# Masks of nine tiles on ScalarE, slot numbers in PSUM, and new orders on three engines of a graph-attention kernel

**Trace summary.** One profiled execution on the slowest core, in us unless ns is written; L12 is line 12 of the kernel. 1 busy time (PEld: TensorE's weight loads), 2 busy tenths in 40 slices (PEclk: granted clock), 3 DMA queues, 4 the chain that ended last, 5 costly groups with the idle time before them and its releaser, 6 DMA issues.

```text
span 175.4 us, 2345 instructions
## 1 busy us (share of the span) xinstructions
PE 148.8 (85%) x808; PEld 110.7 (63%) x808; DVE 114.2 (65%) x267; ACT 56.6 (32%) x104; POOL 100.0 (57%) x95
## 2 busy tenths in 40 slices
PE   6999799999989649899999999999999999642200
PEld 2578588887768437677878778777778584241000
DVE  2485699639995876978996777868294504265700
ACT  3333242035745145042232342333131323505000
POOL 4777887887777777778787878777003000200020
PEclk9999999999999997999999999999999999998555
DMA  5999999999999996838421111112012501300010
GB/s 130 285 323 340 347 355 378 402 398 396 413 395 369 409 330 212 257 117 259 176 90 65 60 62 60 64 60 101 20 64 80 187 32 60 124 2 2 4 60 0
DMA packets 18611, 32.85 MB, mean 187 GB/s; under 512 B 3874, under 2 KB 9634, under 8 KB 17060
## 3 DMA queue, kind: packets, MB, share of 16 engines
q1 hardware_dynamic: 13300, 27.35, 45.1%
q10 hardware_dynamic: 2448, 4.22, 6.5%
q0 software_dynamic: 2848, 1.10, 3.1%
HBM read 23.99 MB, written 8.67 MB: 186 GB/s over the span
## 4 chain that ended last, share of the span: by engine, by line
PE 48%; DVE 20%; POOL 13%; issue 7%; DMA 6%; ACT 2%; POOLq 1%; DVEq 0%
PE main L992 19%; PE main L993 18%; POOL adjv L322 13%; DMA adjv<-adj,idx 4%; DVE xs L578 3%; DVE stats L582 3%; DVE m L545 2%; PE e L1066 2%; PE e L1057 2%; DVE folds L552 2%; DMA ed_in<-edges 2%; DVE folds L619 2%; PE e L1071 2%; PE e L1085 1%; PE e L1014 1%
## 5 line engine op out<-in xcount | busy, mean ns | idle before, releaser
L322 POOL DMA_INDIRECT adjv<-adj,idx x79 | 94.4, 1195 | 25.7 <-issue 23.8
L992 PE MATMUL main<-xh,m 128*128 128x512 f32 x256 | 103.8, 406 | 1.0 <-DVE m L533 1.0
L993 PE MATMUL main<-xl,m 128*128 128x512 f32 x256 | 100.8, 394 | 0.0
L992 PEld LDWEIGHTS main<-xh,m 128*128 128x128 f32 x256 | 48.6, 190 | 13.1 <-issue 3.5
L993 PEld LDWEIGHTS main<-xl,m 128*128 128x128 f32 x256 | 48.7, 190 | 9.4
L578 DVE SCALAR_TENSOR_TENSOR xs<-main,wrow,xs 128x512 f32<-128x512 f32 x12 | 9.0, 751 | 23.6 <-ACT stage L390 23.6
L411 ACT ACTIVATE xs<-xs,sh,rs 128x512 f32<-128x512 f32 x16 | 13.1, 816 | 15.9 <-DVE sh L590 15.9
L390 ACT ACTIVATE stage<-main 128x512 f32<-128x512 f32 x16 | 9.5, 593 | 26.2 <-PE main L993 26.2
L545 DVE TENSOR_SCALAR m<-a 128x2048 fp32r<-128x2048 f32 x12 | 14.7, 1227 | 2.5 <-DMA a<-adj_blocks 2.5
L383 ACT ACTIVATE xh<-xs 128x512 fp32r<-128x512 f32 (+1 forms) x11 | 9.1, 827 | 17.4 <-DMA xs<-x 17.4
L552 DVE TENSOR_TENSOR folds<-m 128x1024 bf16<-128x1024 f32 x12 | 14.6, 1218 | 0.0
(11 more groups left out here) (138 smaller groups left out, 103.0 us busy)
## 6 DMA issues: line engine op xcount, KB each, us to landing
a<-adj_blocks SPq DMA_DIRECT2D x12, 1024.0 KB, 11.8
prod_rows<-stage ACTq DMA_DIRECT2D x16, 257.0 KB, 4.8
out<-xs SPq DMA_DIRECT2D x16, 256.0 KB
xs<-x SPq DMA_DIRECT2D x5, 512.0 KB, 9.5
a<-adj_blocks SPq DMA_DIRECT2D x5, 512.0 KB, 10.2
xs<-x SPq DMA_DIRECT2D x6, 256.0 KB, 5.1
a<-adj_blocks SPq DMA_DIRECT2D x6, 256.0 KB, 5.3
adjv<-adj,idx POOLq DMA_INDIRECT x79, 5.8
```

The lines of the kernel that those rows point to most:

```text
L322: g.indirect_dma_start(adjv[:, c:c + 1], None, flat, bass.IndirectOffsetOnAxis(idx[:, c:c + 1].bitcast(u32), 0)).then_inc(adj_lot[lot], 16)
L992: mm(main[:, t % 4, :], mask, xh[:, k, :], start=(k == 0), stop=False)
L993: last = mm(main[:, t % 4, :], mask, xl[:, k, :], start=False, stop=(k == T - 1))
```

**Starting point.**

- median of three runs: 178.46 us
- profiled execution: 177.38 us, span 175.4 us
- PE busy: 148.8 us (85%)
- DVE busy: 114.2 us (65%)
- ACT busy: 56.6 us (32%)
- POOL busy: 100.0 us (57%)
- longest wait of PE: 5.1 us in 3 waits of `counts` (L1014) for `halves` (L552), the longest 4.1 us
- query starts, on PE: 145.09 us
- last edge gather, on POOL: 121.58 us

**Computes.**

```python
q = (x[sub] @ Wq.T + bq).reshape(-1, 8, 64)
k = (x[obj] @ Wk.T + bk).reshape(-1, 8, 64)
att = ((q * k).sum(-1) / 8).T
scores = zeros((8, n, n)).at[:, sub, obj].set(att)
scores = where(adj == 0, -inf, scores)       # 0 where adj is 1 and no edge lies
scores = scores.at[:, diag, diag].set(1e-7)
attn = softmax(scores, axis=2)
y = x + (attn.sum(axis=0) / 8) @ x
out = layernorm(y)
```

**Patch.** ScalarE makes the masks of tiles 7 to 15 by two activations each, |a - 1| in place and then relu(1 - 3e38 |a - 1|); VectorE keeps those of tiles 4 to 6. The one-hots compare with a copy of the slot numbers in a PSUM bank in place of the tile in SBUF. The lists of VectorE and ScalarE and TensorE's table are reordered. Some semaphores are merged.

```diff
+    BY_ACT = 7
+        numbers = e1[:, 3 * P:4 * P]
+        def wait_mask(eng, t):
+            if t < BY_ACT:
+                eng.wait_ge(sem.masks_made, NR + t - FIRST + 1)
+            else:
+                eng.wait_ge(sem.act_masks, t - BY_ACT + 1)
...
+            def mask(t):
+                act.wait_ge(a_tile[t % TS], 16 * ((t - FIRST) // TS + 1))
+                act.wait_ge(sem.const_vector, 6)
+                copy(a[:, t % RING, :], a[:, t % RING, :], ACT.Abs, bias=minus[:, 0:1]).then_inc(sem.mask_gap, 1)
+                act.wait_ge(sem.mask_gap, t - BY_ACT + 1)
+                copy(mask_of(t), a[:, t % RING, :], ACT.Relu, scale=-BIG, bias=ones_f[:, 0:1]).then_inc(sem.act_masks, 1)
...
-            for t in range(STAGES):
-                keep_raw(t)
-            for t in range(STAGES):
-                save(t)
-                scale_x(t)
+            keep_raw(0)
+            mask(7)
+            keep_raw(1)
+            save(0)
+            scale_x(0)
+            scale_x(1)
+            scale_x(2)
+            keep_raw(2)
+            deviation(0)
+            mask(8)
...
+            save(14)
+            deviation(14)
             turned_sub(one, 0)
+            keep_raw(15)
             turned_obj(one, 0)
...
-                slot_onehots(one, 0, slot_no[:, :], LOTS[n])
+                slot_onehots(one, 0, numbers, LOTS[n])
...
+            v.tensor_copy(numbers, slot_no[:, :]).then_inc(sem.const_vector, 1)
             mask(4)
             mask(5)
-            lot_scan(0)
             base_rows(0)
+            mask(6)
             halves(4)
+            halves(5)
             y_row(0)
             y_stats(0)
-            halves(5)
+            halves(6)
             y_row(1)
+            y_row(2)
+            halves(7)
             y_stats(1)
+            lot_scan(0)
             y_scale(0)
-            mask(6)
+            halves(8)
+            y_stats(2)
+            dve.wait_ge(sem.const_vector, 7)
+            lot_ranks(0)
...
+            lot_ranks(4)
             y_row(12)
             y_stats(12)
+            slot_ids(one, 0)
...
-                (6, 10): [lambda: counts(7)], (6, 14): [lambda: compact(one, 0, LOTS[0])],
-                (13, 7): [lambda: prefix(3)], (13, 14): [lambda: compact(one, 0, LOTS[3])],
-                (14, 8): [lambda: prefix(4)], (14, 13): [lambda: compact(one, 0, LOTS[4])],
-                (15, 3): [fast_ids], (15, 7): [fast_biases], (15, 9): [fast_turn],
+                (5, 13): [lambda: prefix(0)], (6, 1): [lambda: counts(7)],
+                (8, 1): [lambda: compact(one, 0, LOTS[0])],
+                (12, 14): [lambda: prefix(3)], (13, 9): [lambda: compact(one, 0, LOTS[3])],
+                (13, 14): [lambda: prefix(4)], (14, 3): [lambda: compact(one, 0, LOTS[4]), lambda: counts(14)],
+                (14, 5): [lambda: counts(15)],
+                (15, 10): [lambda: fast_ids()],
+                (15, 16): [lambda: fast_turn(), lambda: fast_biases()],
```

More of the change, by code:

```diff
@@ L63, in graph_attention_norm @@
             edges_in edge_tail edge_pad diag_in weights_in biases_in adj_lot0 adj_lot1 adj_lot2 adj_lot3 adj_lot4
-            x_high x_low masks_made halves products raw_copied raw_marked raw_saved0 raw_saved1 raw_saved2 out_done
-            edge_index edge_split edge_values edge_distinct const_vector const_pool const_eye base_exp
-            diag_flag diag_gain live scan totals prefix prefix_copied live_count ranks
+            x_high x_low masks_made mask_gap act_masks halves products raw_copied raw_marked raw_saved0 raw_saved1 raw_saved2 out_done
+            edge_index edge_parts edge_values const_vector const_pool const_eye base_exp
+            diag_gain live scan totals prefix prefix_copied live_count ranks
             counts counts_copied counts_kept base_den base_weight base_shift base_ready
@@ L141, in graph_attention_norm @@
         dsc = sb("dsc", [P, 1], f32)
+        minus = sb("minus", [P, 1], f32)
         slot = sb("slot", [P, 5], f32)
@@ L219, in graph_attention_norm @@
         LAST_LATE = T - RING + 2
-        ROUND_MASKS = NR
         main = pb("main", [P, 4, H])
         e0, e1, e2, e3 = [pb(f"e{i}", [P, H]) for i in range(4)]
+        numbers = e1[:, 3 * P:4 * P]
         def count_bank(n):
             return [e2, e3][n % 2]
+        def wait_mask(eng, t):
[3 more added lines that the diff above has]
+                eng.wait_ge(sem.act_masks, t - BY_ACT + 1)
         def set_of(t):
@@ L263, in load @@
                 if t >= FIRST + TS:
-                    sp.wait_ge(sem.masks_made, NR + t - TS - 3)
+                    wait_mask(sp, t - TS)
                 if t >= RING:
@@ L436, in fix_deviation @@
                 copy(fsd[:, :], fmv[:, 1:2], ACT.Sqrt, bias=eps[:, 0:1]).then_inc(s.y_std, 1)
-            for t in range(STAGES):
-                keep_raw(t)
-            for t in range(STAGES):
-                save(t)
-                scale_x(t)
+            keep_raw(0)
[8 more added lines that the diff above has]
+            mask(8)
             scale_x(3)
-            for t in range(2):
-                deviation(t)
-                normalise(t)
+            save(1)
@@ L447, in _ @@
             keep_raw(3)
+            deviation(1)
+            normalise(0)
+            mask(9)
+            save(2)
             save(3)
[L449 to L458, removed]
+            mask(10)
+            normalise(1)
+            keep_raw(4)
@@ new lines, in _ @@
+            deviation(2)
+            keep_raw(5)
+            scale_x(4)
+            scale_x(5)
+            deviation(3)
+            scale_x(6)
+            save(4)
+            save(5)
+            scale_x(7)
+            keep_raw(6)
+            normalise(2)
+            normalise(3)
+            save(6)
+            keep_raw(7)
+            mask(11)
+            deviation(4)
+            mask(12)
+            mask(13)
+            scale_x(8)
+            keep_raw(8)
+            deviation(5)
@@ new lines, in _ @@
+            normalise(4)
+            scale_x(9)
+            normalise(5)
+            deviation(6)
+            keep_raw(9)
+            normalise(6)
+            save(7)
+            save(8)
+            keep_raw(10)
+            mask(14)
+            deviation(7)
+            normalise(7)
+            scale_x(10)
+            deviation(8)
+            scale_x(11)
+            normalise(8)
+            deviation(9)
+            keep_raw(11)
+            save(9)
+            mask(15)
+            keep_raw(12)
@@ new lines, in _ @@
+            scale_x(12)
+            normalise(9)
+            scale_x(13)
+            deviation(10)
+            save(10)
+            deviation(11)
+            keep_raw(13)
+            save(11)
+            scale_x(14)
+            deviation(12)
+            scale_x(15)
+            normalise(10)
+            deviation(13)
+            normalise(11)
+            save(12)
+            normalise(12)
+            keep_raw(14)
+            save(13)
+            normalise(13)
+            save(14)
@@ L459, in _ @@
+            deviation(14)
             turned_sub(one, 0)
+            keep_raw(15)
             turned_obj(one, 0)
[L461 to L464, removed]
+            save(15)
+            normalise(14)
+            deviation(15)
+            normalise(15)
             copy(spare[:, 0:1], eps[:, :], ACT.Exp)
@@ L498, in _ @@
             v.memset(dsc[:, :], DIAG_SCORE).then_inc(sem.const_vector, 1)
+            v.memset(minus[:, :], -1.0).then_inc(sem.const_vector, 1)
             dve.wait_ge(sem.edges_in, 16)
@@ L508, in edge_parts @@
                 flat = ed_in[:, :, :].rearrange("p c t -> p (c t)")
-                v.tensor_scalar(split[:, 0:2 * EC], flat, 4, None, ALU.logical_shift_right).then_inc(sem.edge_split, 1)
-                v.tensor_scalar(split[:, 2 * EC:4 * EC], flat, 15, None, ALU.bitwise_and).then_inc(sem.edge_split, 1)
-                v.tensor_tensor(distinct[:, :], ed_in[:, :, 0], ed_in[:, :, 1], ALU.not_equal).then_inc(sem.edge_distinct, 1)
+                v.tensor_scalar(split[:, 0:2 * EC], flat, 4, None, ALU.logical_shift_right).then_inc(sem.edge_parts, 1)
+                v.tensor_scalar(split[:, 2 * EC:4 * EC], flat, 15, None, ALU.bitwise_and).then_inc(sem.edge_parts, 1)
+                v.tensor_tensor(distinct[:, :], ed_in[:, :, 0], ed_in[:, :, 1], ALU.not_equal).then_inc(sem.edge_parts, 1)
                 v.memset(vals[:, :, 4:5], 1.0).then_inc(sem.edge_values, 1)
-                dve.wait_ge(sem.edge_split, 2)
+                dve.wait_ge(sem.edge_parts, 2)
                 v.tensor_copy(vals[:, :, 0:2], split[:, 0:2 * EC].rearrange("p (c t) -> p c t", t=2)).then_inc(sem.edge_values, 1)
@@ L519, in diagonal @@
                 dve.wait_ge(sem.diag_in, 16)
-                v.tensor_scalar(mark[:, :, 1], diag[:, :], 1.0, None, ALU.is_equal).then_inc(sem.diag_flag, 1)
-                dve.wait_ge(sem.diag_flag, 1)
```

(193 more changed lines are left out.)

**Predicted.** The prediction took TensorE to set the end: 178.5 us, less 6.5 us of idle time and lowered clock, plus 1.0 us of new waits for ScalarE, gives 173.0 us, range 170.0 to 177.2.

**After the run.** Faster: a run takes 3.8% less time than it did.

The changed kernel takes 171.26 us (median of 10 runs, 170.38 to 172.55) against 178.55 us for the kernel before in the same session: a ratio of 0.9623, 95% interval 0.958 to 0.9666. The profiled execution took 171.64 us, its span is 169.8 us. Ratios here leave disturbed runs out, so they can differ a little from those of the medians.

What follows compares the result with a forecast made beforehand.

Steps and rivals of the forecast that it cites:

- TensorE as the bound, and 6.5 us to be had there: TensorE between 37.4 and 73 us: up to 4.96 us of idle time and about 1.5 us of clock can go.
- About 1 us of new waits for ScalarE: Four masks fit ScalarE tightly between 37.4 and 73 us; tile 7's stands ahead of product 1's copy: about 1 us added.
- The cost of a mask: On ScalarE, estimated 1.9 us for 2048 columns, so 3.8 us a mask and 34 us for nine.
- The last lot has to come earlier, and does, as gathers get faster: TensorE's lot 4 prefix near 118 us; with nine masks off VectorE, GpSimd should end some 6 us sooner, just in time.
- the strongest way to no gain: Gathers don't speed up, TensorE waits about 6 us at the last prefix, ScalarE's masks add 2 us: about 180 us.
- The moved turns and biases and the tail: Turns and bias matmuls behind the last product change place, not TensorE's work before the query; the tail keeps 30 us.

**Why the prediction was right, and what was off.**

**The main cause.** TensorE sets the end, and from its first count of a mask's ones to the query (its products with the query weights) it no longer stands idle: 5.14 us of idle time went, and its matmuls took 2.01 us less at a granted clock of 1.00 in place of 0.98, 7.15 us together, for 7.29 us between the medians (178.55 to 171.26 us). In the two profiled executions 1.44 us of it were lost to a later first count, so that the two figures lie so near each other is in part chance. Two parts of the change do this, and with either undone most of the gain goes. VectorE's list puts the early folds (the half-sums of a mask that TensorE counts) ahead of the one-hots of the first lot (one of the five lots of gathered edges): with that place alone undone for tiles 7 and 8 the kernel took 175.09 us, 0.986 of the kernel before, and TensorE waited 2.70 us for the fold of tile 7. And the masks leave VectorE, not for VectorE's sake but for GpSimd's, whose gathers take longer beside them (1.92 us in place of 0.94): with the masks back on VectorE and all else as changed it took 176.79 us (0.988), and with the masks there and five of the 79 gathers left out 171.34 us (0.962, as the changed kernel). Masks on ScalarE and five gathers more gave 178.55 us (1.008; that it is the very figure of the kernel before is chance). The other moves in the lists of VectorE, ScalarE and TensorE were not undone one by one, so what each of them gives is not shown.

**TensorE as the bound, and 6.5 us to be had there: right.** The forecast read 4.96 us of idle time and 1.5 us of lowered clock between 37.4 and 73 us. That stretch is now full at 35.60 of 35.60 us and at full clock. The busy time fell by 2.01 us where 1.5 was put down to the clock; how much of the rest is clock, and how much fewer breaks in the stream of products, the traces don't part.

**About 1 us of new waits for ScalarE: the term that was mis-sized; it measured nothing.** The cost of a mask was close, 2.00 + 2.01 us against 3.8, and ScalarE is busy for 28.70 of those 35.60 us. The step that failed is the one from a tight list to a wait: tile 7's mask does stand ahead of ScalarE's copy of product 1, which tile 5 waits for, but the copy was done at 46.07 us, some 1.5 us before tile 5's first matmul at 47.63 us. The copy and that matmul, from the timelines of the changed kernel:

```profile
45.49 0.58 ACT L399 ACTIVATE stage<-main 128x512 f32<-128x512 f32 x1
...
47.63 0.39 PE L1069 MATMUL main<-xh,m 128*128 128x512 f32 x1
```

Without that allowance the sum would have been 172.0 us.

**The last lot has to come earlier, and does, as gathers get faster: right, and weightier than the text made it.** The forecast let GpSimd end some 6 us sooner, just in time for TensorE's prefix of the last lot (the matmul that adds up how many of its edges are live). The last gather started at 112.34 us in place of 121.58, 9.2 us sooner: the first started 1.0 us sooner, and the 79 gathers took 86.2 us in place of 94.4. With the masks back on VectorE they took 92.5 us, so the masks carry 6.3 us, as forecast; the slot numbers in PSUM carry 1.1 us (87.3 us with them in SBUF), which the forecast left out and which the end doesn't show: 171.5 us without it. The last lot's sums were ready at 117.07 us, 1.96 us ahead of their prefix at 119.03 us:

```profile
116.91 0.16 DVE L681 CAST tot<-adjv 128x1 bf16<-128x1 f32 x1
...
119.03 0.18 PE L1102 MATMUL e<-tot,before 128*128 128x1 bf16 x1
```

That room comes from 9.2 us, not from 6: with the slot numbers in SBUF, where the last gather started 7.9 us sooner, 0.50 us of it were left. So the forecast's 6 us alone would by this estimate have left a short wait, and that the end came in time owes something to what it left out. What the forecast named as the strongest way to no gain, gathers that don't speed up, is what five more gathers brought about, with 178.55 us; TensorE then waited 4.2 us, at the third lot's prefix and not at the last.

**The moved turns and biases and the tail: right.** The forecast took the turns of the gathered rows and the bias matmuls, moved behind the last product, for a change of place only, and the tail for unchanged. The same 635 matmuls stand ahead of the query, and the tail behind it takes 30.40 us, where it took 30.30 us.

**What to carry to other kernels.**

When the bound engine waits for one producer, ask what it will meet once it comes earlier: here the new orders without the moved masks and slot numbers moved TensorE's wait from an early fold to lots that GpSimd had not yet gathered (5.2 us in three waits), and the kernel came out at 0.990 of the time before, where the whole change reached 0.962. The engine to relieve can be a third one: with the masks back on VectorE, its busy time said little, while its idle time for gathered edges (15.1 us) named the late engine. That idle time is no price: with five gathers left out VectorE still waited 10.5 us for gathered edges, and TensorE for nothing. To tell a busy list from a late neighbour, leave the list as it is and take work from the neighbour; if the time falls as far, the list was never the cause.

**What the runs showed of the hardware.**

- A gather on GpSimd takes 0.94 us alone and about 1.9 us beside a whole VectorE instruction that reads SBUF twice or makes a 2048-column mask in 1.2 us: 1.92 us beside the mask at 117.64 us with the masks on VectorE, and 1.92 us beside the fold at 110.01 us in the changed kernel. Where a fold and a mask follow each other it took 2.37 us (at 79.65 us, masks on VectorE). Beside one-hots whose slot numbers come from PSUM it stays at 0.94. The Trainium skill, SBUF — State Buffer, section Who interferes with whom, says that VectorE and GpSimd share one pair of ports, which an instruction of VectorE takes in a two-port mode, or against GpSimd's reads when both its inputs lie in SBUF; the rows beside the fold and beside the one-hots agree. For the mask the traces name no mode and show only a speed that fits one: 2048 columns in 1.22 us, where the fold takes 1.21 us for 1024.
- A short wait costs TensorE more than itself: with the folds of tiles 7 and 8 behind the one-hots it waited for 2.70 us and then ran from 59 to 62 us at a granted clock of 0.50, the 1.2 GHz level, another 1.5 us.
- The query's eight matmuls took 5.40 us, with a mean granted clock of 0.67, in the run with five gathers fewer, although TensorE had been busy for all of the 101.25 us before them, and 3.70 us at 1.00 in the changed kernel with the same work ahead of them. They took 5.40 us with the masks alone put back on VectorE too, and 3.70 us in the four other variants. No wait explains this; what does stays open.

```profile
138.25 5.40 PE L1135 MATMUL e<-w,xsub_t 128*128 128x512 f32 x8
...
139.40 3.70 PE L1134 MATMUL e<-w,xsub_t 128*128 128x512 f32 x8
```
